# A fused LayerNorm, retention and FFN kernel: smaller load pieces, another load order, and v and g ahead of q and k in two blocks

## What was changed

It reorders and cuts the loads, and moves some of the first sequence's early work. At the start, the x tile 0, the identity and the small constants, and x tiles 1 to 3 are issued first, and GpSimd waits for x tile 2 before it issues the first head's weights, in the order v, g, q, k. The group-norm weight `gn` has a semaphore of its own and is loaded later, so that the transposes wait for the identity and the small constants only. All head weights, `wo` and `wd` are loaded in pieces of 512 KB (as read), spread over a range of chunks. The lower half of `wd` is issued piece by piece in the first FFN block instead of in one go; the first six `wgu` loads go out one a block in blocks 10 to 15 instead of all in block 13. The second block of the first sequence also takes v and g ahead of q and k, with retention slots and normalisation steps moved to fit.

```diff
@@ -187,7 +187,7 @@
     X = nc.alloc_psum_tensor("X", [128, 1024], BF16)
 
     S = {n: Sem(nc, n) for n in (
-        "pe act dve poolc const wo0 "
+        "pe act dve poolc const gn wo0 "
         "xl0 xl1 xa0 xa1 xa2 xa3 xa4 xa5 xa6 xa7 ox0 ox1 ox2 st0 st1 st2 "
         "ogs0 ogs1 ogs2 ogs3 ogl0 ogl1 cs0 cs1 cs2 cs3 "
         "wgu0 wgu1 wgu2 wgu3 wgu4 wgu5 wdb wdc pc0 pc1 pc2 pc3 "
@@ -215,10 +215,14 @@
     t_const = [None]
 
 
+    gn_tok = [None]
+
     def consts():
-        c = S["const"]
-        for o_, i_ in ((idm_sb, idm_d), (sml_sb, sml_d), (gn_sb, gn_d)):
-            t_const[0] = dma(SP, c, o_[:, :], i_[:, :])
+        for o_, i_ in ((idm_sb, idm_d), (sml_sb, sml_d)):
+            t_const[0] = dma(SP, S["const"], o_[:, :], i_[:, :])
+
+    def gn_load():
+        gn_tok[0] = dma(SP, S["gn"], gn_sb[:, :], gn_d[:, :])
 
     cs_tok = [None] * NB
 
@@ -564,15 +568,28 @@
         def slot(self, j):
 
             i, part = j // 3, j % 3
-            if self.s == 0 and j < 4:
-                if j == 1:
-                    self.at_kt(0)
-                elif j == 2:
-                    self.upd(0)
-                    self.at_kt(1)
-                elif j == 3:
-                    self.out(0)
-                    self.upd(1)
+
+            if self.s == 0 and j < 0:
+                return
+            u = j % 12 if self.s == 0 and j < 18 else -1
+            if u == 10:
+                self.gate(i - 1)
+                return
+            if u in (0, 1, 2, 3):
+                if u == 0 and i >= 2:
+                    self.og_t(i - 2)
+                elif u == 1:
+                    self.at_kt(i)
+                    if i:
+                        self.gate(i - 1)
+                elif u == 2:
+                    self.upd(i)
+                    self.at_kt(i + 1)
+                elif u == 3:
+                    self.out(i - 1)
+                    if i >= 2:
+                        self.og_t(i - 2)
+                    self.upd(i)
                 return
             if part == 0:
                 if 0 <= i - 2 < 64:
@@ -591,11 +608,16 @@
 
     w_src = ((wq_d, "wq"), (wk_d, "wk"), (wv_d, "wv"), (wg_d, "wg"))
 
-    def w_load(s, h, which):
+    def w_load(s, h, which, j):
+
         wi = (0, 1, 2, 1)[h]
         src, p = w_src[which]
         POOL.wait(w_use[wi])
-        w_tok[(s, h, which)] = dma(POOL, S[p + "ABC"[wi]], WB[wi][which][:, :], src[h, :, :])
+        w_tok[(s, h, which)] = dma(POOL, S[p + "ABC"[wi]], WB[wi][which][:, j * 1024:(j + 1) * 1024],
+                                   src[h, :, j * 1024:(j + 1) * 1024])
+
+    def w_pieces(s, h):
+        return [(s, h, w, j) for w in (2, 3, 0, 1) for j in range(4 if w > 1 else 2)]
 
     pc_tok = [None] * 4
 
@@ -605,38 +627,39 @@
 
     wo_tok = [None]
 
-    def wo_load(q):
+    def wo_load(k):
         POOL.wait(*xa_free)
-        wo_tok[0] = dma(POOL, S["wo0"], wo_sb[:, q * 4096:(q + 1) * 4096], wo_d[:, q * 4096:(q + 1) * 4096])
+        wo_tok[0] = dma(POOL, S["wo0"], wo_sb[:, k * D:(k + 1) * D], wo_d[:, k * D:(k + 1) * D])
 
     def wo_scale():
-        POOL.wait(wo_tok[0], t_const[0])
+        POOL.wait(wo_tok[0], gn_tok[0])
         for k in range(16):
             wo_tok[0] = POOL.do(lambda e, k=k: e.tensor_scalar(
                 out=wo_sb[:, k * D:(k + 1) * D], in0=wo_sb[:, k * D:(k + 1) * D],
                 scalar1=gn_sb[:, k % 4:k % 4 + 1], scalar2=2.0, op0=ALU.mult, op1=ALU.mult), sPC)
 
-    def wd_load(q):
-        POOL.wait(w_use[1] if q < 4 else w_use[2])
-        wd_tok[q // 4] = dma(POOL, S["wdb" if q < 4 else "wdc"], wd_sb[:, 3 * q * D:(3 * q + 3) * D],
-                             fdw_d[:, 3 * q * D:(3 * q + 3) * D])
+    def wd_load(m):
+        up = m // 12
+        POOL.wait(w_use[1 + up])
+        wd_tok[up] = dma(POOL, S["wdc" if up else "wdb"], wd_sb[:, m * D:(m + 1) * D], fdw_d[:, m * D:(m + 1) * D])
 
 
     paced = {}
 
-    def pace(s, first, fns):
+    def pace(s, first, last, fns):
         for n, f in enumerate(fns):
-            paced.setdefault((s, first + n), []).append(f)
+            paced.setdefault((s, first + n * (last - first + 1) // len(fns)), []).append(f)
 
     for s_ in range(SEQ):
-        for h_, first in ((1, 0), (2, 12), (3, 32)):
-            pace(s_, first, [lambda s_=s_, h_=h_, w=w: w_load(s_, h_, w) for w in range(4)])
-        pace(s_, 48, [lambda q=q: wd_load(q) for q in range(4, 8)])
+        for h_, first, last in ((1, 0, 7), (2, 16, 23), (3, 30, 37)):
+            pace(s_, first, last, [lambda a=a: w_load(*a) for a in w_pieces(s_, h_)])
+        pace(s_, 46, 61, [lambda m=m: wd_load(m) for m in range(12, 24)])
     pieces = [lambda m=m, up=up: precast(m, up) for m in range(HM) for up in range(2)]
-    pace(0, 4, pieces[0:8])
-    pace(0, 16, [lambda q=q: wo_load(q) for q in range(4)])
-    pace(0, 20, pieces[8:20])
-    pace(0, 36, pieces[20:48])
+    pace(0, 8, 15, pieces[0:16])
+    pace(0, 24, 29, pieces[16:28])
+    pace(0, 30, 37, pieces[28:32])
+    pace(0, 38, 45, [lambda k=k: wo_load(k) for k in range(16)])
+    pace(0, 46, 61, pieces[32:48])
 
 
     wgu_tok = [None] * 6
@@ -738,68 +761,84 @@
 
 
     xa_load(0)
-    xa_load(1)
-    w_load(0, 0, 2)
-    w_load(0, 0, 3)
     consts()
-    xa_load(2)
-    xa_load(3)
-    w_load(0, 0, 0)
-    w_load(0, 0, 1)
-    SP.wait(w_tok[(0, 0, 2)])
+    for t in range(1, 4):
+        xa_load(t)
+    POOL.wait(xa_tok[2])
+    for a_ in w_pieces(0, 0):
+        w_load(*a_)
+    SP.wait(w_tok[(0, 0, 0)])
     cs_load(0)
     for t in range(4, 8):
         xa_load(t)
+    gn_load()
+    ln_tok = {}
+
+    def ln0_pair(t):
+        ln0_stats(t)
+        ln0_stats(t + 1)
+        t_c = ln0_chain(t % 4, 2)
+        ln_tok[t] = ln0_apply(t, t_c)
+        ln_tok[t + 1] = ln0_apply(t + 1, t_c)
+
     pend = []
-    ln_tok = {}
-    for t0 in (0, 2):
-        for t in (t0, t0 + 1):
-            ln0_stats(t)
-        tc_ = ln0_chain(t0, 2)
-        for t in (t0, t0 + 1):
-            ln_tok[t] = ln0_apply(t, tc_)
-            if t < 2:
+    ln0_pair(0)
+    ln_trans(0, 0, ln_tok[0])
+    ln_trans(0, 1, ln_tok[1])
+    ln0_pair(2)
+    cs_load(1)
+    for t in range(8, 12):
+        xa_load(t)
+
+    def ln0_step(bi, n):
+
+        t = 4 * (bi + 1)
+        if bi == 0:
+            if n in (2, 3):
+                ln_trans(0, n, ln_tok[n])
+            elif n == 8:
+                ln0_pair(t)
+            elif n == 10:
                 ln_trans(0, t, ln_tok[t])
-    for n in range(1, NB):
-        cs_load(n)
-
-    def ln0_step(bi, g):
-
-        t = 4 * (bi + 1)
-        if g < 4:
-            ln0_stats(t + g)
-            if g == 3:
+                ln_trans(0, t + 1, ln_tok[t + 1])
+                ln0_pair(t + 2)
+            return
+        if bi == 1 and n in (1, 2):
+            ln_trans(0, 5 + n, ln_tok[5 + n])
+        if bi == 3:
+            return
+        if n == 0:
+            cs_load(bi + 1)
+        if n < 4:
+            ln0_stats(t + n)
+            if n == 3:
                 ln_tok["c"] = ln0_chain(0, 4)
-        elif g in (4, 7):
+        elif n in (4, 7):
             for u in range(2):
-                tt = t + u + (2 if g == 7 else 0)
+                tt = t + u + (2 if n == 7 else 0)
                 ln_tok[tt] = ln0_apply(tt, ln_tok["c"])
                 if tt + 4 < NCH:
                     xa_load(tt + 4)
-        elif g in (5, 6, 8, 9):
-            tt = t + (5, 6, 8, 9).index(g)
+        elif n in (5, 6, 8, 9):
+            tt = t + (5, 6, 8, 9).index(n)
             ln_trans(0, tt, ln_tok[tt])
 
     for s in range(SEQ):
         ret = Ret(s)
         for bi in range(16):
-            for n, g in enumerate((4, 5, 6, 7, 8, 9, 10, 11, 0, 1, 2, 3) if s == 0 and bi == 0 else range(12)):
+            for n, g in enumerate((4, 5, 6, 7, 8, 9, 10, 11, 0, 1, 2, 3) if s == 0 and bi < 2 else range(12)):
                 if s == 0 and bi < 3:
-                    if bi == 0 and n in (2, 3):
-                        ln_trans(0, n, ln_tok[n])
                     ln0_step(bi, n)
                 ret.slot((bi - 1) * 12 + n)
                 proj(s, bi, g)
                 if s == 1 and bi == 0 and g == 2 and pend:
                     ln_trans(1, *pend.pop())
-            if bi == 13:
-                for q in range(6):
-                    wgu_free[q] = w_use[0]
-                n_wgu[0] = 0
-                for m in range(6):
-                    wgu_load(m)
-        for q in range(4):
-            wd_load(q)
+            if bi >= 10:
+                if bi == 10:
+                    for q in range(6):
+                        wgu_free[q] = w_use[0]
+                    n_wgu[0] = 0
+                wgu_load(bi - 10)
         for b in range(NB):
             for m in range(HM):
                 for up in range(2):
@@ -810,7 +849,10 @@
                         ln_trans(s + 1, *pend.pop())
                 if m + 6 < HM:
                     wgu_load(m + 6)
-                if s == 0 and b == 0 and m == 7:
```

(8 more changed lines are left out.)

## What the kernel has to compute

```python
xn = layernorm(x)                                   # over 1024 features
q, k = rotary(xn @ Wq), rotary(xn @ Wk)             # 4 heads of 256; q * 256**-0.5
v = xn @ Wv                                         # 4 heads of 512
# retention, gamma_h = 1 - 2**(-5-h), in chunks:
#   o = (q k^T * D) v + (q * cross_q) S ;  S = gamma**chunk * S + (k * cross_k)^T v
o = rmsnorm(o, gn_weight)                           # per head
s = (o * silu(xn @ Wg)) @ Wo
h = silu(xn @ w_gate.T) * (xn @ w_up.T)             # hidden 3072
g = silu(h @ w_down.T)
out = x + s * g
```

## The kernel as it stood

| what | us |
|---|---|
| median of 3 runs (range) | 2181.6 (2179.6 to 2468.89) |
| profiled execution, its own time | 2182.0 |
| its span, slowest core (all cores) | 2180.5 (2166.4 to 2180.5) |
| PE busy | 2098.3 (96%) |
| PE weight load busy | 984.1 (45%) |
| DVE busy | 697.7 (32%) |
| ACT busy | 609.5 (28%) |
| POOL busy | 300.0 (14%) |
| DMA: moved, mean rate | 242.19 MB, 111 GB/s |

### Profiler output for the unedited kernel

The page is one execution under the profiler, slowest core; times in us unless marked ns, Lnnn a source line. Parts: engine busy times, 40 slices in busy tenths (PEclk is TensorE's granted clock), DMA queues, the critical chain, the costliest instruction groups (busy, mean ns, idle before and its releaser), DMA issues.

```text
span 2180.5 us, 30484 instructions; the slowest of 8 cores (2166.4 to 2180.5 us)
## 1 busy us (share of the span) xinstructions
PE 2098.3 (96%) x10576; PEld 984.1 (45%) x10576; DVE 697.7 (32%) x1149; ACT 609.5 (28%) x1153; POOL 300.0 (14%) x888
## 2 busy tenths in 40 slices
PE   3889999989999999999999999999999999999998
PEld 1344444434444444444444444444444444444444
DVE  3544444433123122132134444444421111211211
ACT  2445444433101101101114444445420110110110
POOL 0123333325000000000002232323200000000000
PEclk9999999999999999999999999999999999999999
DMA  8336645577633523434623030405363252351422
GB/s 213 66 60 108 109 69 90 81 142 137 212 130 116 185 96 134 166 97 146 144 97 68 25 74 20 80 20 136 64 213 120 96 182 87 115 175 68 135 87 78
DMA packets 80647, 242.19 MB, mean 111 GB/s; under 512 B 9200, under 2 KB 26736, under 8 KB 77936
## 3 DMA queue, kind: packets, MB, share of 16 engines
q1 hardware_dynamic: 66096, 185.70, 25.3%
q0 software_dynamic: 14400, 54.53, 16.6%
HBM read 261.17 MB, written 46.14 MB: 141 GB/s over the span
## 4 chain that ended last, share of the span: by engine, by line
PE 92%; DMA 5%; DVE 1%; ACT 1%; issue 1%; SPq 0%; DVEq 0%; ACTq 0%
PE R L358 58%; PE U L702 15%; PE OA L721 10%; DMA wgu<-wgu_bf 2%; PE U L480 2%; PE OA L510 2%; DMA og_sp<-ogst 2%; DMA xa<-x 1%; PE X L552 1%; PE OA L505 1%; PE R L445 1%; PE X L462 1%; PE X L337 1%; ACT xnT L345 0%; DVE ropeA L385 0%
## 5 line engine op out<-in xcount | busy, mean ns | idle before, releaser
L358 PE MATMUL R<-xnT,wgu 128*128 128x512 bf16 x3072 | 672.8, 380 | 9.6 <-DMA wgu<-wgu_bf 9.3
L358 PEld LDWEIGHTS R<-xnT,wgu 128*128 128x128 bf16 x3072 | 300.2, 98 | 372.0 <-issue 16.9
L702 PE MATMUL U<-wd_sb,hT 128*128 128x512 bf16 x1536 | 336.7, 379 | 0.0
L674 DVE TENSOR_TENSOR hT<-sg,R 128x512 bf16<-128x512 bf16 x192 | 131.8, 688 | 511.3 <-PE R L358 510.2
L665 ACT ACTIVATE sg<-R 128x512 bf16<-128x512 f32 x192 | 114.6, 597 | 543.7 <-PE R L358 540.6
L702 PEld LDWEIGHTS U<-wd_sb,hT 128*128 128x128 bf16 x1536 | 150.0, 98 | 179.3
L721 PE MATMUL OA<-wo_sb,ogl 128*128 128x512 bf16 x1024 | 226.2, 379 | 0.0
L490 DVE SCALAR_TENSOR_TENSOR S<-S,U 128x1024 bf16<-128x1024 bf16 x112 | 136.8, 1221 | 250.9 <-PE U L480 250.9
L729 DVE TENSOR_TENSOR g<-g,OA 128x1024 f32<-128x1024 f32 x32 | 39.1, 1222 | 434.5 <-PE OA L721 434.5
L721 PEld LDWEIGHTS OA<-wo_sb,ogl 128*128 128x128 bf16 x1024 | 100.2, 98 | 120.8
L713 ACT ACTIVATE g<-U 128x1024 f32<-128x1024 f32 x32 | 32.7, 1023 | 427.1 <-PE U L702 427.1
(11 more groups left out here) (90 smaller groups left out, 1837.4 us busy)
## 6 DMA issues: line engine op xcount, KB each, us to landing
wgu<-wgu_bf SPq DMA_DIRECT2D x192, 512.0 KB, 3.7
og_sp<-ogst SPq DMA_DIRECT2D x128, 128.0 KB, 1.8
ogl<-og_sp SPq DMA_DIRECT2D x32, 512.0 KB, 5.7
ox<-x SPq DMA_DIRECT2D x32, 512.0 KB, 5.2
out<-ox SPq DMA_DIRECT2D x32, 512.0 KB, 2.9
wd_sb<-fdw POOLq DMA_DIRECT2D x16, 768.0 KB, 14.4
xa<-x SPq DMA_DIRECT2D x16, 512.0 KB, 10.7
xl<-x SPq DMA_DIRECT2D x16, 512.0 KB, 4.0
```

Source lines behind the costliest of these rows:

```text
L358: ins = e.matmul(ring[r][:, :], l, m, start=(k == 0), stop=(k == KC - 1))
L674: t_ev = DVE.do(lambda e: e.tensor_mul(out=hT[:, m * 512:(m + 1) * 512], in0=sg[:, g0:g0 + 512], in1=ring[r][:, :]), sDVE)
L702: ins = e.matmul(U[:, n * 512:(n + 1) * 512], hT[:, k * 512 + tt * 128:k * 512 + (tt + 1) * 128], wd_sb[:, k * D + n * 512:k * D + (n + 1) ...
```

## Measured

The kernel now needs 1.4% less time.

| | before | after |
|---|---|---|
| time, us | 2179 to 2182 | 2148.7 and 2148.8 |
| ratio after to before (95% interval) | | 0.9857 (0.9828 to 0.9885) |
| span of the profiled execution, us | 2180.5 | 2147.2 |
| PE busy, us | 2098.3 | 2092.5 |
| PE idle, us (span less busy) | 82.2 | 54.7 |

The change made the kernel 1.4% faster, some 31 us where 43 were forecast. The time lies inside the forecast range, and by the 2% bound the outcome is "within 2%".

The account below looks back on a forecast made before the run. The prediction took TensorE to bound the kernel, busy 2098.3 of 2180.5 us. Start 15, waits 10.4 and 9.3, and clock 8 gave about 43 us off 2181.6, or 2139 us, between 2122 and 2162.

Parts of the forecast that it names:

- The two late waits: In the first sequence's last blocks, TensorE's waits behind an og store, 10.4 us, and for wgu, 9.3 us, would both go.
- The clock: Clock granted 0.95 over 100 us and 0.98 over 140 us would come back, saving about 5 and 3 us.
- The start: At the kernel's start, the first v group would begin near 17 us instead of 32.12, a gain of 15.
- The ramp: Block 1 may wait a few us for x tiles, made up by savings among stalls between 60 and 160 us.
- The strongest way to a slower kernel: Third x tile still lands near 32 us, held weights bring the first group to about 48, later waits remain: about 2198.

## Looking back

### Why the prediction was right in the main and 10 us too large

The main cause of the gain is that the `wd` weights are no longer loaded by several 1.5 MB loads close together. Cutting and spreading the loads behind the start gave, alone, some 22 us, and most of it lies here: with `wd` back in 1.5 MB loads at its old times, and the six early `wgu` loads in one go, the kernel took 2167.7 us. With the same bytes at the same times in 512 KB pieces it took 2150 to 2153, and with 1.5 MB loads spread over time 2149 to 2152 (the six `wgu` loads in one go in both); the kernel after, cut and spread, takes 2148.7. Either half of the remedy would have done, and both together add some 2 us more, which lies inside the intervals. So, beside that burst of `wgu`, long loads close together account for 16 of the 22 us; what the other cut loads gave was not tried alone.

**The two late waits: right in size, the cause half right.** The prediction took away 10.4 us behind the og store and 9.3 us for `wgu`. Idling between 400 and 640 us fell from 19.5 to 1.1 us, and with only the later loads changed the kernel gained 22 us (ratio 0.9897). But the prediction laid both waits to bursts, six `wgu` loads in one queue beside the `wd` loads and then the lower `wd` loads in one go, and credited the spreading. With these bursts left in and only `wd` cut, waits of 1.3 and 2.4 us were left of the 8.9 and 6.2 with 1.5 MB loads. And the six `wgu` loads in one go, beside a `wd` that was cut and spread, left the kernel at 2148.5 us.

**How a store stops TensorE.** The copy into `ogst` needs the store of four chunks earlier to have landed. Before, the longest store took 37.6 us, as the view of the tile `og_sp` in the kernel before says:

```profile
DMA to landing us min/median/max: 1.8/5.4/37.6
```

PE then waited 10.4 us. With the burst of 1.5 MB loads it was 36.2 us and 8.9, with the burst of pieces 28.5 us and 1.3: the landing less the wait is 27.2 to 27.3 us each time. That is the slack of four buffers, and stores of 22.8 and 20.5 us cost nothing.

The store was late for two reasons. It stood behind the six `wgu` loads of its own queue: with `wd` cut and spread it took 20.5 us behind them, and at most 3.5 where they went out one a block. And the queue of GpSimd shared the engines with it. Between 430 and 450 us, with the burst of `wd`, the two queues sent about the same number of packets, 495 and 520 with 1.5 MB loads and 776 each with pieces. But a packet of the GpSimd queue carried 3.8 KB and took 0.44 us with the long loads, against 1.8 KB and 0.23 us with pieces (the bytes, and the share of 16 engines' 20 us, divided by the packets). So the queue of the store moved 1.82 MB in these 20 us beside long loads, and 2.77 MB beside pieces. The Trainium skill ("DMA: Bandwidth & Descriptors", section "Queues, rings and completion order") says that within a queue a DMA engine takes descriptors in order and that it takes turns between the queues packet by packet. The trace agrees with both: 20.5 us behind the six loads against 3.5 without them, and the equal numbers of packets. Whether sending the six `wgu` loads one by one would alone have removed the wait behind the store was not tried: the long loads never ran at their old times without that burst.

**The clock: a term of 8 us that measured under 6.** The prediction multiplied the loss of the mean clock, 0.95 over 100 us and 0.98 over 140, by the length of the two stretches. The drops are gone: 1.00 in both, the 2.4 GHz level. But PE's busy time over the whole kernel fell by 5.8 us only, of which the products with `wgu` have 4.0 (672.8 to 668.8 us for 3072 matmuls). The step that failed is the arithmetic: a mean clock over a stretch also counts the time in which PE idles and loses nothing by a low clock. In the kernel before, the lowest clock, 0.59, stood in 10 us of which PE was busy for 2.45:

```profile
470.00:480.00 10.00, 2.45 (x8) 1.08 (x9) 0.00 (x0) 1.45 (x3) 0.00 (x0) 0.59 0.55 123
```

**The start: 15 us forecast, 9 measured.** The first v group began at 23.3 us, not at 17. The estimate divided what the first group needs, 2.65 MB of x and v weights, by the 155 GB/s of the old first 20 us. The rate came out nearly so, the bytes did not: up to the first v group the kernel after wrote 151 GB/s, which is 3.5 MB.

```profile
0.00:23.30 23.30, 2.02 (x16) 1.57 (x17) 10.35 (x32) 5.68 (x5) 6.97 (x16) 1.00 0.79 151
```

The fourth x tile, 0.5 MB, and a part of the weights issued behind v moved before v was complete. The new start and block order alone gave 10 us (ratio 0.9953). Whether the kernel would start sooner if GpSimd did not wait for the third x tile, until 11.56 us, was not tried.

**The ramp: taken as even, and it was.** The prediction took the stalls that the new order brings to block 1 as made up by what it saves up to 160 us. Stalls moved rather than went: x tile 4 reaches the statistics at 41.6 us, since the SyncE queue holds it until the q weights have landed, and PE idles 11.4 us between 20 and 60. Idling in the first 160 us fell by 9.0 us in all, hardly more than the 8.8 us by which the first v group came earlier.

So of the 43 us forecast, the start missed 6, the clock about 2, and the waits 1.3; the spans differ by 33.3. All the misses go one way; none made up for another.

**The strongest way to a slower kernel did not come.** It needed the third x tile to land at 32 us as before and hold the weights back till then; the tile released them at 11.56.

### What to carry to other kernels

Hold the landing time of a small store or ring load against the slack of its buffers (here 27 us for four): below it, a full DMA queue cost nothing; above it, each microsecond stopped TensorE. After the waits of 8.9 and 10.4 us the clock fell too, to 0.88 and 0.90 over ten us of full work behind them, and after one of 2.4 us for `wgu` to 0.95; after the one of 1.3 us it stayed at 1.00. Where bulk loads share the engines with such transfers, cut them or space them; either was worth about 16 us here. The Trainium skill's rule to move at least 1 MiB with each DMA for the highest bandwidth ("DMA: Bandwidth & Descriptors", section "Rules for kernel authors") does not settle such a case: this kernel was faster by 16 us with 512 KB reads in place of 1.5 MB ones at the same times, and the engines wrote about as much in the 50 us of the burst (175 and 167 GB/s).

### What the runs showed of the hardware that was not expected

Cutting a load helped the other queue and not the load itself. With the same bytes issued at the same chunks and the DMA engines full, the store behind the six `wgu` loads landed after 28.5 us beside 512 KB pieces and after 36.2 beside 1.5 MB loads; but the last of the upper `wd` pieces took up to 26.9 us to land, where the last long load took 19.4. The numbers of packets of the two queues are close in both kernels while both have work (on core 0 577 and 582 with long loads, 845 and 843 with pieces), so what a queue gets depends on the length of the other's packets, 3.8 or 1.8 KB here. Over the whole kernel the GpSimd queue moved the same 54.5 MB in 14,400 packets before and in 29,952 after.
